# Attention's row maxima split on GpSimd, turned in a score bank and copied by ScalarE; selection by two bits per round

## The edit

In the pipelined part of attention (units 6 to 111; the first six units keep the old way), VectorE keeps the reductions and only signals that a unit's maxima are ready. GpSimd makes the two bf16 parts. TensorE transposes them, two steps after the step of the unit's last maximum slot, into the next bank of the score ring, and ScalarE copies them to SBUF, between the second and third exponential of that step. One semaphore, `bank_read`, counts what ScalarE has read, exponentials and copies. The maximum slots of a step move half a step earlier in TensorE's order. The selection takes two bits per round: 16 rounds (the last of one bit), in each of which VectorE counts against three trial thresholds and one matmul of three columns sums the counts.

```diff
+BITS, DIGIT = 31, 2
+DIGITS = [(max(0, top - DIGIT), min(DIGIT, top)) for top in range(BITS, 0, -DIGIT)]
+WAYS = (1 << DIGIT) - 1
...
+        TURN_STEPS = 2
+        last_max_step = {u: max(k for k, ops in enumerate(slots_at) if MAX_OPS[u][-1] in ops) for u in range(AHEAD, NU)}
+        turn_step = {u: last_max_step[u] + TURN_STEPS for u in range(AHEAD, NU)}
+        turned_at = [[u for u in range(AHEAD, NU) if turn_step[u] == k] for k in range(len(STEPS))]
+        turned_last = [u for u in range(AHEAD, NU) if turn_step[u] >= len(STEPS)]
+
+
+        score_bank, turned_bank = {}, {}
+        banks = 0
+        for k in range(len(STEPS)):
+            for s in range(GH):
+                if s == GKV:
+                    for u in turned_at[k]:
+                        turned_bank[u] = banks
+                        banks += 1
+                score_bank[k, s] = banks
+                banks += 1
+        for u in turned_last:
+            turned_bank[u] = banks
+            banks += 1
...
+        def turn(u, turned):
+            t = unit(u)[1]
+            for i in range(-(-width[t] // P)):
+                split = max_split[:, u % 2, i]
+                if packed(t, i):
+                    last = nc.tensor.transpose(turned[0:MAX_PARTS * GKV, i * P:(i + 1) * P],
+                                               split[:, :, 0:GH:2].rearrange("p a v -> p (a v)"), ident)
+                else:
+                    last = nc.tensor.transpose(turned[:, i * P:(i + 1) * P],
+                                               split.rearrange("p a h -> p (a h)"), ident)
+            return last
...
-                turned = max_scores[0:MAX_PARTS * GH, n % M_RING, 0].bitcast(BF16)
-                for i in range(-(-width[t] // P)):
-                    split = max_split[:, u % 2, i]
-                    if packed(t, i):
-                        last = nc.tensor.transpose(turned[0:MAX_PARTS * GKV, i * P:(i + 1) * P],
-                                                   split[:, :, 0:GH:2].rearrange("p a v -> p (a v)"), ident)
-                    else:
-                        last = nc.tensor.transpose(turned[:, i * P:(i + 1) * P],
-                                                   split.rearrange("p a h -> p (a h)"), ident)
-                last.then_inc(max_ready, 1)
+                turn(u, max_scores[0:MAX_PARTS * GH, n % M_RING, 0].bitcast(BF16)).then_inc(max_ready, 1)
...
+                if not turned_here:
+                    if u >= base + 2:
+                        dve.wait_ge(split_ready, u - base - 1)
+                    row_maxima(u).then_inc(row_max_ready, 1)
+                    continue
                 if u >= base + 2:
                     dve.wait_ge(max_ready, slot_of[(u - 2,)] + 1)
+                link(row_maxima(u))
...
+                def split_maxima(u):
+                    blocks = -(-width[unit(u)[1]] // P)
+                    high = max_split[:, u % 2, 0:blocks, 0, :]
+                    pool.wait_ge(row_max_ready, u - AHEAD + 1)
+                    if u >= AHEAD + 2:
+                        pool.wait_ge(s_ready, turned_bank[u - 2] + 1)
+                    nc.gpsimd.tensor_copy(high, row_max[:, u % 2, 0:blocks]).then_inc(high_ready, 1)
+                    pool.wait_ge(high_ready, u - AHEAD + 1)
+                    nc.gpsimd.tensor_tensor(max_split[:, u % 2, 0:blocks, 1, :], row_max[:, u % 2, 0:blocks], high,
+                                            ALU.subtract).then_inc(split_ready, 1)
+
+                for k in range(len(STEPS)):
+                    for u in range(AHEAD, NU):
+                        if last_max_step[u] == k - 1:
+                            split_maxima(u)
...
+                def copy_turned(u):
+                    t = unit(u)[1]
+                    n = turned_bank[u]
+                    act.wait_ge(s_ready, n + 1)
+                    if u >= AHEAD + 2:
+                        act.wait_ge(rows_set[u % 2], rows_by(u - 2, AHEAD))
+                    turned = scores[0:MAX_PARTS * GH, n % S_RING].bitcast(BF16)
+                    w = width[t] // P * P
+                    last = nc.scalar.copy(max_rows[:, u % 2, 0:w], turned[:, 0:w])
+                    if w < width[t]:
+                        last = nc.scalar.copy(max_rows[0:MAX_PARTS * GKV, u % 2, w:w + P],
+                                              turned[0:MAX_PARTS * GKV, w:w + P])
+                    last.then_inc(bank_read, 1)
...
-                        act.wait_ge(s_ready, GH * k + s + 1)
+                        if s == GKV:
+                            for m in turned_at[k]:
+                                copy_turned(m)
+                        n = score_bank[k, s]
+                        act.wait_ge(s_ready, n + 1)
                         nc.scalar.activation(probs[0:keys, k % P_RING, s, o:width[t]],
-                                             scores[0:keys, (GH * k + s) % S_RING, o:width[t]], ACT.Exp,
-                                             scale=float(HD) ** -0.5).then_inc(p_ready, 1)
+                                             scores[0:keys, n % S_RING, o:width[t]], ACT.Exp,
+                                             scale=float(HD) ** -0.5).then_inc(bank_read, 1)
...
+                def turn_rows(u):
+                    n = turned_bank[u]
+                    pe.wait_ge(split_ready, u - AHEAD + 1)
+                    if n >= S_RING:
+                        pe.wait_ge(bank_read, n - S_RING + 1)
+                    turn(u, scores[0:MAX_PARTS * GH, n % S_RING].bitcast(BF16)).then_inc(s_ready, 1)
...
-                        n = GH * k + GKV * p + v
+                        n = score_bank[k, GKV * p + v]
                         if n >= S_RING:
-                            pe.wait_ge(p_ready, n - S_RING + 1)
+                            pe.wait_ge(bank_read, n - S_RING + 1)
...
                     ops = slots_at[k]
-                    cut = len(ops) // 2
+                    cut = -(-len(ops) // 2)
+                    for op in ops[:cut]:
+                        run_slot(op)
                     score_pair(k, 0)
                     if k >= 2 and not ends(k - 2):
                         outputs(k - 2, 1)
-                    for op in ops[:cut]:
+                    for u in turned_at[k]:
+                        turn_rows(u)
+                    for op in ops[cut:]:
                         run_slot(op)
                     score_pair(k, 1)
                     if k >= 1:
                         outputs(k - 1, 0)
                         if ends(k - 1):
                             outputs(k - 1, 1)
-                    for op in ops[cut:]:
-                        run_slot(op)
...
-                for n in range(BITS):
-                    link(nc.vector.tensor_scalar(trial[:], level[:], 1 << (BITS - 1 - n), None, ALU.bitwise_or))
-                    nc.vector.tensor_scalar(flags[:], v[:], trial[:].bitcast(F32), 0.0, ALU.is_ge, ALU.add,
-                                            accum_out=count[:, 0:1]).then_inc(counted, 1)
+                for n, (shift, bits) in enumerate(DIGITS):
+                    ways = (1 << bits) - 1
+                    link(nc.vector.tensor_tensor(trial[:, 0:ways], steps_sb[:, n, 0:ways], level[:].to_broadcast([P, ways]),
+                                                 ALU.bitwise_or))
+                    for k in range(ways):
+                        counts = nc.vector.tensor_scalar(way_flags[:, k], v[:], trial[:, k:k + 1].bitcast(F32), 0.0, ALU.is_ge, ALU.add,
+                                                         accum_out=count[:, k:k + 1])
+                    counts.then_inc(counted, 1)
                     dve.wait_ge(summed, n + 2)
-                    link(nc.vector.tensor_scalar(keep[:], count_ps[:, 0:1], wanted[:], None, ALU.is_ge))
-                    link(nc.vector.copy_predicated(level[:], keep[:], trial[:]))
+
+
+                    link(nc.vector.tensor_scalar(kept[:, 0:ways], count_ps[:, 0:ways], wanted[:], 0.0, ALU.is_ge, ALU.add,
+                                                 accum_out=digit[:]))
+                    link(nc.vector.tensor_scalar(step[:], digit[:], float(1 << shift), None, ALU.mult))
+                    link(nc.vector.tensor_tensor(level[:], level[:], step[:], ALU.bitwise_or))
...
+        "digit_steps": np.tile(np.array([[(k + 1) << shift if k + 1 < 1 << bits else 0 for k in range(WAYS)] for shift, bits in DIGITS],
+                                        np.int32).reshape(1, -1), (P, 1)),
```

More of the change, by code:

```diff
@@ L734, in attention @@
         rows_set = [sem("max_rows_in_q_even"), sem("max_rows_in_q_odd")]
+        row_max_ready = sem("row_max_ready")
+        high_ready = sem("max_high_parts_ready")
+        bank_read = sem("score_banks_read")
         s_ready = sem("scores_ready")
         p_masked = sem("probs_masked")
-        p_ready = sem("probs_ready")
         p_used = sem("probs_used")
@@ L742, in attention @@
```

(89 more changed lines are left out.)

## The computation

```python
h = tok(x, W1, b1, W2, b2, W3, b3)        # 3x3 patches gated by a sigmoid, to 64 channels
h = concatenate([h, txt], axis=1)          # (8, 3264, 64): 3136 image rows + 128 text rows
h = h + attn(layernorm(h), Wq, Wk, Wv, Wo)
h = h + ffn(layernorm(h), ...)

def attn(h, ...):                          # 8 query heads of size 8, 4 key/value heads, rotary, causal
    scores = einsum('bhqd,bhkd->bhqk', q, k) / sqrt(8) + triu(-inf)
    attn = softmax(scores, axis=-1)        # needs the maximum of each row of scores
    return einsum('bhqk,bhkd->bhqd', attn, v) -> (b, s, 64) @ Wo.T

def ffn(x, ...):
    weights = x @ wr + br                  # one number per row
    sel = the int(0.5 * s) - 1 rows of each batch with the largest weights
    y = (gelu(sel @ w1 + b1) @ w2 + b2) * weights[sel]
    return zeros.at[sel].set(y) + x
```

## Baseline

| | |
|---|---|
| median of 3 runs | 4820.3 us (4817.37 to 4822.45) |
| the profiled execution | 4811.98 us, its span 4810.3 us |
| PE (TensorE matmul) busy | 4311.9 us (90%) |
| DVE (VectorE) busy | 3876.7 us (81%) |
| ACT (ScalarE) busy | 3554.9 us (74%) |
| POOL (GpSimd) busy | 595.0 us (12%) |

### One profiled run, no edit

The page is one execution under the profiler, slowest core; times in us unless marked ns, Lnnn a source line. Parts: engine busy times, 40 slices in busy tenths (PEclk is TensorE's granted clock), DMA queues, the critical chain, the costliest instruction groups (busy, mean ns, idle before and its releaser), DMA issues. The chain is left out here.

```text
span 4810.3 us, 104863 instructions
## 1 busy us (share of the span) xinstructions
PE 4311.9 (90%) x42608; PEld 1497.7 (31%) x42608; DVE 3876.7 (81%) x4523; ACT 3554.9 (74%) x7172; POOL 595.0 (12%) x1086
## 2 busy tenths in 40 slices
PE   8888884799999999999999999999999999998893
PEld 2333331233333333333333333333333333332222
DVE  3444455899989989998999899899989998993675
ACT  3444441588888888888888888888888888887671
POOL 1222221110010011001000100010011001000220
PEclk9999995799999999999999999999999999999895
DMA  4333223100010010001000100010010000000324
GB/s 133 95 99 101 88 73 96 35 11 6 6 40 11 6 35 13 7 6 40 9 8 6 40 9 8 20 27 8 6 38 11 8 6 7 4 3 14 105 72 113
DMA packets 136804, 171.26 MB, mean 36 GB/s; under 512 B 27020, under 2 KB 111636, under 8 KB 135556
## 3 DMA queue, kind: packets, MB, share of 16 engines
q1 hardware_dynamic: 133588, 159.80, 12.1%
q10 hardware_dynamic: 2736, 4.76, 0.3%
HBM read 98.00 MB, written 65.65 MB: 34 GB/s over the span
## 5 line engine op out<-in xcount | busy, mean ns | idle before, releaser
L877 DVE TENSOR_REDUCE part_max<-max_scores 128x2 f32<-128x1024 f32 (+3 forms) x3024 | 3161.6, 1106 | 297.6 <-PE max_scores L835 203.1
L1004 ACT ACTIVATE probs<-scores 128x512 f32<-128x512 f32 (+4 forms) x6272 | 2993.6, 538 | 513.0 <-PE scores L1035 407.7
L1059 PE MATMUL out_acc<-probs,v_keys 128*32 128x256 f32 (+2 forms) x23424 | 1778.8, 375 | 0.4 <-POOL probs L984 0.4
L835 PE MATMUL max_scores<-k_rows,q_rows 48*128 48x512 bf16 (+3 forms) x6272 | 1116.5, 369 | 181.1 <-DVE part_max L877 111.3
L1035 PE MATMUL scores<-q_rows,k_rows 50*128 50x512 bf16 (+4 forms) x6272 | 1215.2, 351 | 53.4 <-ACT probs L1004 45.8
L984 POOL TENSOR_SCALAR_AFFINE_SELECT probs<-probs 128x256 f32<-128x256 f32 (+1 forms) x832 | 336.1, 404 | 3334.6 <-ACT probs L1004 3333.0
L835 PEld LDWEIGHTS max_scores<-k_rows,q_rows 48*128 48x128 bf16 x6272 | 296.1, 93 | 1263.2 <-DVE part_max L877 724.8
L1059 PEld LDWEIGHTS out_acc<-probs,v_keys 128*32 128x32 f32 x23424 | 461.1, 108 | 724.5 <-issue 612.6
L1035 PEld LDWEIGHTS scores<-q_rows,k_rows 50*128 50x128 bf16 x6272 | 470.8, 94 | 415.8 <-ACT probs L1004 245.5
L568 ACT ACTIVATE gate<-gate_ps,b_sb 128x448 f32<-128x448 f32 x252 | 148.3, 631 | 285.1 <-PE gate_ps L481 264.6
L842 PE MATMUL max_scores<-masks_sb 64*128 64x128 bf16 (+1 forms) x3264 | 208.7, 206 | 0.0
(11 more groups left out here) (121 smaller groups left out, 2196.0 us busy)
## 6 DMA issues: line engine op xcount, KB each, us to landing
q_terms_dram<-q_st SPq DMA_DIRECT2D x168, 112.0 KB
q_rows<-q_terms_dram SPq DMA_DIRECT2D x160, 96.0 KB, 2.2
v_keys<-v_blocks_dram SPq DMA_DIRECT2D x16, 832.0 KB, 9.6
v_blocks_dram<-v_st SPq DMA_DIRECT2D x24, 512.0 KB, 3.4
x_taps<-in_x SPq DMA_DIRECT2D x96, 116.0 KB, 2.9
k_rows<-k_terms_dram SPq DMA_DIRECT2D x32, 306.0 KB, 6.7
k_terms_dram<-k_st SPq DMA_DIRECT2D x168, 56.0 KB
h_dram<-h SPq DMA_DIRECT2D x28, 224.0 KB, 1.9
```

The costliest lines, as they stand in the source:

```text
L835: last = nc.tensor.matmul(max_scores[to:to + m, n % M_RING, v, 0:keys], q_rows[rows, g, p, q0:q0 + m], k_rows[rows, u // BU % KEY_RING, g, ...
L877: nc.vector.tensor_reduce(part_max[0:m, u % 2, i, :, p, c], max_scores[0:m, n % M_RING, :, 0:keys], AX_X, ALU.max).then_inc(max_used, 1)
L1004: nc.scalar.activation(probs[0:keys, k % P_RING, s, o:width[t]], scores[0:keys, (GH * k + s) % S_RING, o:width[t]], ACT.Exp, scale=float(H ...
L1059: last = nc.tensor.matmul(out_acc[VW * s:VW * s + VW, lo:hi], v_keys[0:keys, u // BU % KEY_RING, g, j, v * VW:(v + 1) * VW], probs[0:keys, ...
```

## Timing with the edit

Faster: a run takes 1.8% less time than it did.

The changed kernel takes 4730.18 us (4728.16 to 4732.27) against 4820.93 us before: a ratio of 0.9815 with a 95% interval of 0.9803 to 0.9827, or 91 us less. The forecast was 4755 us. The profiled execution has a span of 4726.4 us against 4810.3 us.

The account below looks back on a forecast made before the run. The prediction took VectorE to set attention's pace while maxima are made. From 4820 us it took 55 us for attention (half of about 105) and 10 us for selection, giving 4755 us, between 4705 and 4808.

Parts of the forecast that it names:

- VectorE paced attention before: Attention while maxima are made: VectorE sets the pace, busy 46.26 of 50 us against ScalarE's 42.75.
- ScalarE and the held bank would take back half of the gain: Attention: ScalarE's copy adds 50 us and holds one of three score banks, leaving about 55 of 105 us.
- 80 us of VectorE's work: Attention: copy (0.40 us) and two split operations (0.17 us each) leave VectorE, 0.75 us for each of 106 units.
- 25 us of waits: Attention, VectorE's path: waits of the chain and the transposition's slot vanish, estimated at 0.2 to 0.3 us per unit.
- the second pass cannot go more than 5% faster: Attention: without maxima ScalarE reaches 44.87 of 50 us, so about 5% (44.87/42.75) is gained before another limit shows.
- The selection was mis-sized: Selection: 31 rounds of 1.81 us (56 us) become sixteen of 2.95 us (46 us), saving about 10 us.
- GpSimd or the held bank would stall TensorE 1.5 us at each turn: Attention, strongest way to the other side: late split or held bank stalls TensorE at 106 turns, about 4860 us; slower 0.10.

## Review

### Why the prediction was right, and where its terms were off

The main cause of the measured outcome is that the split and the copy of the maxima left VectorE, and their transposition the ring of maximum scores that VectorE empties: with all three put back there (the new order of the slots, the delay and the new selection kept), the kernel took 4778.4 us instead of 4730.2, so that the move is worth 48 us of the 91. An undisturbed attention batch, one in which the clock did not fall, took 440.7 to 441.2 us then, against 434.9 us. The rest is 17 us for the new order of the maximum slots (4795.2 to 4778.4 us with the work on VectorE in both), 14 us of selection (read from the timeline: 56.0 us to 41.7 us) and a remainder of 9 to 11 us. The remainder is put down to turning a unit two steps after its last slot, which no run undid alone: the old kernel less its 14.3 us of selection takes 4804 to 4807 us, and 4795.2 us is left with the delay; by batches (444.7 to 444.0 us) it is only 6 us. These terms make up the 91 us because each is counted from the last, so the sum is no proof of them.

The forecast was 25 us too high: 17 us for the order of the slots, which had no term, 4 us for the selection, and some 4 us in attention (55 us forecast, 48 us of move and 11 us of remainder found).

- **That VectorE paced attention before: right.** It was busy 46.26 of 50 us there, against 42.75 us for ScalarE. Between the first exponentials and the last maximum its busy time fell by 69.6 us with the change, and the stretch by 65.7 us; with the work put back its busy time was 61.3 us higher and the stretch 49.3 us longer. The Trainium skill, Perfetto Trace Analysis, section Identifying the Most-Contended Engine, says that the engine with the highest occupancy is to be optimized first, and that the busy share of TensorE's matmuls is no good measure of how close TensorE is to its limit; the trace agrees, since TensorE was busy 94% of this stretch before and 96% after, and still did the same work in less time.
- **That ScalarE and the held bank would take back half of the gain: the remainder came out near, in part by luck.** The forecast had 80 us of VectorE's work and 25 us of waits to win, and lost half of the 105 us, which left 55 us. Both terms were too large. VectorE's busy time differs by 61.3 us with the move and without, and its idle time did not fall with the change (294.8 us before, 298.8 us after), so that it shows no waits won; and of the 61.3 us the kernel kept 48, so that about a fifth was lost and not half. What the copy costs on ScalarE was not measured, since no run leaves it out. A second copy there, which nobody reads, was: it made an undisturbed batch 3.7 us longer, some 30 us over eight batches, and the whole kernel 42 us longer, for 41.7 us of busy time. So the kind of cost that was forecast exists.
- **That the second pass cannot go more than 5% faster, by ScalarE's 44.87 of 50 us without maxima: not a limit.** After the change ScalarE reached 47.10 us in such a window. The step was harmless, since the stretch became only 2% shorter.
- **A term was missing: the order of the slots.** The forecast gave nothing for the slots that move half a step earlier, and so did the expectation written for the experiment, since the cyclic order of TensorE's work stays. With the old order put back the kernel took 17 us more with the work on VectorE, and 20 us more by the median with the work moved; but there one run of four was only 4 us slower, so that the second figure is loose. Not settled is why the order matters: the edit changes the place of the slots and, where a step has an odd number of them, which half gets one more, and part of its effect comes with the granted clock (with the old order put back, batches that begin at half clock took 440.7 us, the others 436.4 to 437.1 us, against 434.9 us).
- **The selection was mis-sized.** The forecast took 0.42 us for each added counting and 2.95 us a round, so 10 us saved. The instructions overlap: three countings begin 0.35 us apart, so two more cost 0.70 us instead of 0.84; the other additions cost 0.15 us instead of 0.3; a round takes 2.66 us, and 14.3 us were saved.
- **That GpSimd or the held bank would stall TensorE 1.5 us at each turn: it did not come.** By the list of waits, ScalarE waited 2.5 us in the whole span for TensorE before these copies, and TensorE's weight loads waited 3.9 us for these copies; no wait of TensorE for GpSimd's split stands in the list. Nor did TensorE's waits for the exponentials, which free the same banks, grow: 291 us before, 282 us after.

A theory of the experiments fell too: that VectorE still paces after the change, one for one. With the split alone back the kernel took 11 us more by the median (some 5 us by its undisturbed batches) for 23.5 us of added busy time, and with the transposition and its copy alone back 19 us more; only both together cost 48 us. So VectorE has some room now, and the first microseconds put back on it are cheap, while ScalarE's are dear, although VectorE is still the busier of the two (91% of the stretch against 88%). That the three banks of scores, through which TensorE in its one order of work depends on ScalarE, carry that cost is argued, not shown. What part of the 19 us, and so of the 48 us, is VectorE's time and what part the slot that the transposition takes in the ring of maximum scores was not separated.

### What to carry to other kernels

Beside TensorE, take work from the engine whose busy share is highest in the stage, even if it costs the other engine more per piece (0.40 us became 0.56 us here), but price the receiver by a run with the added work doubled: here that showed that a further microsecond on ScalarE costs more than one on VectorE (an undisturbed batch became 3.7 us longer for the 41.7 us of a second copy, 0.6 us longer for the 23.5 us of the split), so that nothing more should be given to it. When several small parts move together, undo them one at a time and all at once: 11 and 19 us alone and 48 us together say that the price of one part depends on where the other runs. An edit that only shifts the order of the work on one engine can be worth about as much as one that moves work (17 us against the 19 us of transposition and copy alone), and wants a term of its own. Where the clock falls in some batches and not in others, compare batches in which it did not fall beside the medians.

### What was not expected of the hardware

TensorE's granted clock falls for some 14 us at the start of some batches and not of others. Five windows of the kernel after, where the first narrow units of a batch run:

```profile
1755.00:1760.00 5.00, 4.82 (x77) 2.28 (x76) 3.46 (x6) 3.73 (x16) 2.99 (x9) 1.00 0.13 35
1760.00:1765.00 5.00, 4.25 (x49) 1.83 (x50) 2.12 (x2) 3.91 (x16) 2.29 (x6) 0.78 0.54 120
1765.00:1770.00 5.00, 4.82 (x46) 1.57 (x39) 3.04 (x4) 2.67 (x7) 0.57 (x2) 0.50 1.04 266
1770.00:1775.00 5.00, 5.00 (x30) 0.92 (x27) 3.78 (x4) 3.09 (x6) 0.15 (x1) 0.50 0.96 237
1775.00:1780.00 5.00, 5.00 (x60) 1.57 (x59) 3.45 (x4) 3.40 (x8) 1.48 (x4) 0.86 0.19 48
```

TensorE is busy 4.25 of 5 us where the fall begins, then runs at 0.50, which is 1.2 GHz, and comes back to 2.4 GHz. The batch takes 439.3 us instead of 434.9: one such fall costs 4.4 us. The kernel with the split back on VectorE shows the same price (439.9 against 435.5 us). The Trainium skill, TensorE: Matmul & The Clock Gate, section What's actually happening, says that the clock has these two levels and follows how busy TensorE has been; the trace agrees on the levels, and the fall comes where TensorE was less busy. But the batch that follows begins with TensorE even less busy, 4.00 of 5 us, and keeps the full clock:

```profile
2199.00:2204.00 5.00, 4.00 (x52) 1.88 (x52) 2.24 (x3) 4.38 (x17) 2.52 (x7) 1.00 0.46 110
```

The changed kernel's profile shows one fall of 14 us in attention, the old kernel's none and the one with the second copy on ScalarE four; short ones of 3 to 7 us stand in all three. What decides whether a batch has one was not tried.
